# A shorter software pipeline (fewer rounds between its steps) in the table stage of the third graph layer

### What does this kernel compute?

```python
alpha = _segment_softmax(e, dst, n)
m = jax.ops.segment_sum(alpha[:, :, None] * z[src], dst, num_segments=n)
h1 = jax.nn.elu(m.reshape(n, HEADS * HID))
z2 = h1 @ W2.T
e2 = _leaky((z2 @ a2[:OUT_DIM])[src] + (z2 @ a2[OUT_DIM:])[dst])
alpha2 = _segment_softmax(e2, dst, n)
```

### What does the change do?

Each engine's loop over rounds keeps its steps and their order within a round. The distances between steps are shortened: on VectorE the subtraction and the addition run one round behind the minimum instead of two; on ScalarE the eviction of the transpose runs two rounds behind the exponential instead of three, and the copy of the product three rounds behind it instead of five; on TensorE the product runs two rounds behind (the transpose stays at one) instead of three. No buffer, operation or semaphore is added or taken away.

```diff
@@ z2_vector
-            for r in range(NB + 2):
-                if r >= 2:
-                    b = r - 2
+            for r in range(NB + 1):
+                if r >= 1:
+                    b = r - 1
                     u = t1[b % 3]
                     e.wait_ge(z_exp, b + 1)
                     e.tensor_scalar(u[:, :], u[:, :], -1.0, None, ALU.add).then_inc(*dv.up())
@@ z2_scalar
-            for r in range(NB + 5):
-                if r >= 5:
-                    b = r - 5
+            for r in range(NB + 3):
+                if r >= 3:
+                    b = r - 3
                     ps, o = banks[4 + b % 4], ro2[b % 4]
                     e.wait_ge(tab_ps, 2 * NB + b + 1)
                     if b >= 4:
                         e.wait_ge(tab_out[b % 4], tab_stored(2, b - 4))
                     e.activation(ADS[:, b:b + 1], ps[:, 257:258], ACT.Copy)
                     e.activation(o[:, 0:257], ps[:, 0:257], ACT.Copy).then_inc(tab_copied, 1)
-                if 3 <= r < NB + 3:
-                    b = r - 3
+                if 2 <= r < NB + 2:
+                    b = r - 2
                     e.wait_ge(z_tr, b + 1)
@@ z2_tensor
-            for r in range(NB + 3):
-                if r >= 3:
-                    b = r - 3
+            for r in range(NB + 2):
+                if r >= 2:
+                    b = r - 2
                     e.wait_ge(z_T, b + 1)
                     if b >= 4:
                         e.wait_ge(tab_copied, 2 * NB + b - 3)
```

### What does the profiler show before the change?

How to read it: one execution, slowest core, us unless ns; L and a number is a source line. 1 busy time by engine, 2 the same in 40 slices (tenths; PEclk the granted TensorE clock), 3 DMA queues, 4 the chain that set the end, 5 groups by cost and what they waited for, 6 DMA issues and landing times.

```text
span 5818.0 us, 75022 instructions
## 1 busy us (share of the span) xinstructions
PE 4087.1 (70%) x17699; PEld 2858.6 (49%) x17699; DVE 3487.9 (60%) x10013; ACT 3190.6 (55%) x7093; POOL 3281.7 (56%) x3443
## 2 busy tenths in 40 slices
PE   1987566667662597968887777646566656797998
PEld 1655444445442485646665565534444444333665
DVE  4367666666667535868787777755555555622111
ACT  0455566666662232568888887556666666433222
POOL 0013777777773744367777777467777777111222
PEclk9988787887886598978899888878878787898999
DMA  3094454544541344244444444344444444200110
GB/s 100 35 266 107 139 142 139 139 139 140 140 138 49 104 128 121 82 126 135 134 132 131 130 130 133 98 133 134 132 132 134 134 132 132 76 20 26 36 32 27
DMA packets 347490, 659.77 MB, mean 113 GB/s; under 512 B 78834, under 2 KB 196608, under 8 KB 346664
## 3 DMA queue, kind: packets, MB, share of 16 engines
q0 software_dynamic: 156336, 433.43, 27.1%
q1 hardware_dynamic: 190732, 221.55, 12.9%
HBM read 540.63 MB, written 115.42 MB: 113 GB/s over the span
## 4 chain that ended last, share of the span: by engine, by line
PE 24%; issue 14%; POOL 14%; DVE 9%; ACT 4%; DMA 4%; DVEq 1%; POOLq 0%; SPq 0%; ACTq 0%
POOL AR L953 9%; PE ps L1169 5%; PE ps L2534 3%; PE ps L2515 3%; DMA AR<-D_z,SRCI 3%; PE ps L2224 3%; PE ps L2021 2%; POOL AR L1620 2%; PE ps L2236 1%; POOL D_sx L1610 1%; DVE AR L1040 1%; DVE AR L1062 1%; PE ps L1132 1%; PE ps L2010 1%; ACT AR L1216 1%
## 5 line engine op out<-in xcount | busy, mean ns | idle before, releaser
L953 POOL DMA_INDIRECT AR<-D_z,SRCI x1856 | 1764.1, 951 | 712.3 <-issue 502.1
L1169 PE MATMUL ps<-AR 128*128 128x264 f32 (+2 forms) x5568 | 1758.1, 470 | 223.0 <-issue 112.3
L1169 PEld LDWEIGHTS ps<-AR 128*128 128x128 f32 x5568 | 1243.1, 234 | 529.6 <-issue 268.8
L953 POOL DMA_INDIRECT AR<-D_h,SRCI x928 | 894.9, 964 | 283.2 <-issue 245.3
L1216 ACT ACTIVATE AR<-iota_n,NREL 128x128 f32<-128x128 f32 x2784 | 881.2, 389 | 19.9 <-PE ps L1169 12.6
L1040 DVE TENSOR_TENSOR AR<-AR,ps 128x1024 f32<-128x1024 f32 x696 | 836.5, 1202 | 0.0
L1062 DVE TENSOR_TENSOR AR<-ps,AR 128x264 f32 (+2 forms) x1392 | 587.9, 422 | 161.7 <-DVE AR L1062 129.4
L1219 ACT ACTIVATE AR<-AR,ones 128x512 f32<-128x512 f32 x696 | 502.2, 722 | 22.6
L1140 PE MATMUL ps<-ident,AR 128*128 128x128 f32 (+2 forms) x174 | 61.4, 353 | 624.9 <-DVE AR L988 624.9
L986 DVE TENSOR_TENSOR AR<-AR 128x128 f32<-128x128 f32 (+2 forms) x174 | 49.0, 282 | 746.0 <-SPq L943 744.3
L1233 ACT ACTIVATE AR<-ps 128x128 f32<-128x128 f32 (+2 forms) x174 | 46.8, 269 | 707.9 <-PE ps L1140 703.0
(11 more groups left out here) (434 smaller groups left out, 7657.2 us busy)
## 6 DMA issues: line engine op xcount, KB each, us to landing
AR<-D_rel SPq DMA_DIRECT2D x348, 256.0 KB
D_sx<-AR SPq DMA_DIRECT2D x8, 6370.0 KB
AR<-D_z,SRCI POOLq DMA_INDIRECT x1856
AR<-D_h,SRCI POOLq DMA_INDIRECT x928
D_y<-AR SPq DMA_DIRECT2D x106, 128.0 KB, 1.7
AR<-in_L_ffn_Wd SPq DMA_DIRECT2D x8, 1024.0 KB, 12.4
AR<-D_mask SPq DMA_DIRECT2D x58, 128.0 KB
D_h<-AR SPq DMA_DIRECT2D x49, 132.0 KB, 1.7
```

What stands on the lines that cost most here:

```text
L953: e.indirect_dma_start(out=GV[:, u % 48, :], out_offset=None, in_=D_row[L.i], in_offset=bass.IndirectOffsetOnAxis(ap=SRCI[:, u:u + 1], axi ...
L1169: t = e.matmul(banks[n % 3][:, 0:YW], Sr[:, u % 8, :], GV[:, u % 48, :], start=(i == 0), stop=(i == 1))
```

### How long did it take before?

| | before |
|---|---|
| median of three runs | 5827.41 us |
| profiled execution, its own time | 5819.79 us |
| span of the profiled execution | 5818.0 us |
| PE busy | 4087.1 us (70%) |
| PE weight loads | 2858.6 us (49%) |
| VectorE (DVE) busy | 3487.9 us (60%) |
| ScalarE (ACT) busy | 3190.6 us (55%) |
| GpSimd (POOL) busy | 3281.7 us (56%) |
| mean granted clock of TensorE | 0.848 |

### Faster or slower?

Change in run time: +0.67%.

The changed kernel takes 5862.42 us, the median of five runs (5856.24 to 5872.83), against 5827.41 us before (5819.79 to 5834.86 in five runs), so 35 us more by the medians. The ratio, which takes in all 14 runs of the changed kernel, is 1.0067, with a 95% interval of 1.0053 to 1.0083: 39 us slower, between 31 and 48. That is small beside the kernel and clear of its scatter. The profiled execution has a span of 5859.8 us against 5818.0 us, so 41.8 us more.

A forecast was written before the change was run, and what follows sets the result against it. The prediction took VectorE, then TensorE, to bound the stage, and hand-off loops to slow it after the change. First blocks 4 us plus steady blocks 31 us, less 1 for the drain, gave +34 us: 5861 us, between 5845 and 5884.

The forecast's parts named there:

- What bounds the stage: Stage from 3728 to 3794 us: VectorE limits until about 3748 us, then TensorE, busy 10.00 us of 10, 1.09 us per block.
- The loop over the copy: ScalarE and TensorE: product, column copy, eviction, next product take 1.07 + 0.33 + 0.39 + 0.1 = 1.89 us per block, not 1.09.
- VectorE's loop: Subtraction right behind the minimum: at least 1.33 us, shorter than the first loop; adds about 0.5 us per block while GpSimd runs.
- The first part: First 20 us of the stage: some 8 blocks done instead of 10, costing two blocks at 1.9 us, or 4 us.
- The clock behind that: TensorE's full clock should hold at the slower pace; if it falls to half level, up to 30 us more.
- The drain: End of the stage: a shorter drain may return 1 or 2 us.
- The steady term: The other 39 blocks of the stage cost 0.8 us more each, or 31 us.
- The other side: Queues hide the hand-offs, TensorE stays the limit at 1.09 us per block, 5826 us; chance 0.05 for the same time.

### Why was the prediction right?

The main cause: the shorter distances make each block wait for the block before it. ScalarE reaches the eviction of a block's transpose only behind the copy of the previous block's product, which has just been started, and TensorE's next product waits for that eviction. The distance from product to product went from 1.09 to 1.95 us in the steady part, the stage from 65.2 to 104.3 us, and the kernel from 5827.41 to 5862.42 us. With only VectorE's distance put back the distance between products stayed at 1.95 us and the kernel took 5868.08 us; with ScalarE's and TensorE's put back together it fell to 1.44 us and the kernel took 5845.10 us. The prediction, 5861 us and between 5845 and 5884, named this loop.

- **What bounds the stage.** The prediction took TensorE to be the limit, busy 10.00 us of 10 at 1.09 us per block, behind a first part in which VectorE is the limit while GpSimd works. Its 56 matmul records in 10 us, six to a block, give 1.07 us; the products start 1.09 us apart (3752.86 and 3753.95 us). After the change TensorE is busy only 7.02 us of 10. Of the 0.86 us added to a block 0.59 us is its idle time; the rest is recorded as busy, as the product starts without its weights loaded ahead and nothing follows behind the transpose to overlap with it.
- **The loop over the copy.** From product to copy, eviction and next product it was put at 1.07 + 0.33 + 0.39 + 0.1 = 1.89 us and measures 1.95 us. The difference is mostly the first leg, 1.18 us instead of 1.07 (the last leg, eviction to product, is 0.04 us shorter than assumed): in the kernel before, TensorE's weight load ran 0.11 us ahead of the product it belongs to (3752.75 and 3752.86 us), after the change both start together, as both wait for the eviction, and the product's four passes take 1.14 us instead of 1.04. So the steady blocks cost 0.86 us more each, not 0.8.
- **VectorE's loop does not add in the steady part.** The prediction called the loop of minimum, exponential, subtraction and addition at least 1.33 us long and thus hidden behind the other. It put the three legs behind the subtraction's start at 0.29 us each, the time of one operation; they measure 0.33, 0.34 and 0.33 us (and the addition itself takes 0.43 us, not 0.29), so the loop is 1.44 us long. Shortened alone, it gave 5845.10 us for the kernel, about half of the loss; with it taken out of the full change the round stayed at 1.95 us. The longer loop sets the steady pace, the shorter ones cost nothing beside it.
- **What was missed: a second loop.** The prediction named one loop through ScalarE and TensorE. There are two. TensorE runs the next block's transpose behind the product, and the product of that next block waits for the eviction of this transpose; this loop is 1.84 us long. With the copy alone put back, the kernel still took 5856.90 us. This did not change the forecast, as the longer of the two is the one that was summed, but "put the copy back" would have been a poor remedy: it returned 6.4 of the 39.1 us of the stage.
- **The first part.** The prediction had the first 20 us do 8 blocks instead of 10, for 4 us. The traces give 4.4 us: the ninth product starts 20.5 us behind the stage's first minimum before (at 3748.49 us) and 24.9 us after (at 3757.71 us). But the way there was not as forecast. It assumed 2.5 us a block, set by VectorE, and a full clock. VectorE's minima do start 2.56 us apart (3740.04 and 3742.61 us), but the products start 2.98 us apart (3742.37, 3745.35, 3748.34 us), each taking 2.09 us, at a granted clock of 0.50, the lower of the two levels, until about 3752 us; in the kernel before the clock was already at 1.00 from 3738 us on. So here too the longer loop was the one through ScalarE and TensorE. With VectorE's loop put back the ninth product still starts 23.6 us behind the first minimum, 3.1 of the 4.4 us; with VectorE's loop shortened alone it is 24.4 us, 3.9 of them. The two do not add up. That the term came out at 4 us is in part luck; the counts were too high as well, 10 and 8 where 8 and 6 products had started after 20 us.
- **The clock behind that.** It was said to hold at the new pace, and in the steady part it did: 1.00 with TensorE busy 7.02 us of 10. The low clock of the first part had not been forecast.
- **The drain.** One or two us were to come back from fewer rounds. None did: from the last product's start to the last copy's start it is 1.1 us before (3792.00 to 3793.14 us) and 1.2 us after (3835.84 to 3837.08 us), and from the last minimum to the last copy 5.8 us before and 6.2 us after. There are fewer rounds, but each is longer.
- **The sum.** 4 + 31 - 1 = 34 us were forecast. The stage gives 4.4 us for the first eight products, 34.6 us for the forty behind them (78.1 us instead of 43.5) and 0.1 us at the end, 39.1 us. The steady term was sized 3 to 4 us too low and the drain 1 us. The medians differ by 35.0 us, but the means over all runs, 5866.9 us in 14 and 5827.9 us in 5, by 39.0 us as the stage does. So the forecast was about 5 us low, and that it lies 1 us beside the medians' difference is luck.
- **The other side.** That queues hide the hand-offs and the time stays at 5826 us did not happen: the three idle times of 0.59, 0.93 and 1.00 us repeat in every steady round.

The Trainium skill, Perfetto Trace Analysis, section Optimization Strategy, says to find the gaps on the engine that should be saturated and who ends them, and that the same gap repeating can mean too few buffers. The first half leads straight to the eviction here (0.59 us in every round). For the second the measurement decides: the rings of buffers are the same as before, where the gap was absent, and the gap comes and goes with the distances in rounds alone.

### What carries over to other kernels?

- In a software pipeline across engines that each run in program order, write down for every engine which instruction stands right ahead of the one that the next stage waits for, and close the loops. The pace is the longest of the loops and the fullest engine. One or two rounds more between two steps are what kept these loops (1.44, 1.84 and 1.95 us, all above TensorE's 1.09 us) from showing; they cost nothing measurable at the drain.
- Several loops may have nearly the same length. Undoing the part that seems guilty then returns little (0.11 us of 0.86 here), and a large wait on another engine (45.4 us) may be only what the pace leaves over. Put parts back one at a time and read the distance from round to round.
- When a change acts on 1% of the span, measure the stage in the trace: its length repeated between kernels of the same pace to 1.5 us (103.0, 104.3, 104.5 us), while the runs of one kernel scatter by 15 us.

### What did the runs show of the hardware?

The slower start of the stage had not been expected. With the same work per block, TensorE's clock came up from 0.50 to 1.00 about 20 us behind the stage's first minimum, where it had taken 10 us before. Until then the kernel before had been handed blocks about 2.0 us apart and the changed one 2.5 us apart and more; while the clock was at 0.50 the loop over ScalarE and TensorE was 2.98 us long, with TensorE busy 8.58 us of 10 at the low clock. In the traces of the experiments, one each, the clock came up 10 us behind the first minimum with TensorE's product put back alone, 16 us with VectorE's loop put back, 17 us with the copy put back, and 13 us with only VectorE's loop shortened.

A clock that has come up can fall again. With the product put back, and with only VectorE's loop shortened, it fell to 0.50 about 20 us behind the first minimum and stayed there for 3 to 4 us. In the 4 us before the fall TensorE had been busy 1.8 and 1.6 us. Why it fell in these two traces alone is not shown.

VectorE's minimum and subtraction took more than twice their time while GpSimd multiplied in SBUF. In the kernel after, in order of time:

```profile
3741.74 9.71 POOL L959 TENSOR_TENSOR AR<-AR 128x256 f32<-128x256 f32 x15
...
3748.91 0.71 DVE L2100 TENSOR_SCALAR AR<-AR 128x256 f32<-128x256 f32 x1 [0.48 <-ACT AR L2134]
3749.65 0.72 DVE L2104 SCALAR_TENSOR_TENSOR AR<-AR 128x256 f32<-128x256 f32 x1
...
3750.29 0.70 DVE L2107 TENSOR_SCALAR AR<-AR 128x256 f32<-128x256 f32 x1
...
3751.61 0.29 DVE L2100 TENSOR_SCALAR AR<-AR 128x256 f32<-128x256 f32 x1 [0.63 <-ACT AR L2134]
3751.94 0.43 DVE L2104 SCALAR_TENSOR_TENSOR AR<-AR 128x256 f32<-128x256 f32 x1
3752.28 0.29 DVE L2107 TENSOR_SCALAR AR<-AR 128x256 f32<-128x256 f32 x1
```

GpSimd's last multiplication of that stretch ends at 3741.74 + 9.71 = 3751.45 us, between the slow ones and the fast ones. It is not TensorE's clock: in the kernel before that was at 1.00 from 3738 us on, and the minimum still took 0.70 us at 3746.09 us and 0.28 us at 3748.08 us, with GpSimd's last multiplication ending at 3747.88 us. The Trainium skill, GPSIMD Engine Reference, section Key points, says that GpSimd shares its SBUF interfaces with VectorE and that they contend for VectorE instructions with two SBUF inputs or in a two-port mode. The trace agrees for the addition, which reads two SBUF tensors: 0.72 us against 0.43 us. The minimum, at 0.70 us against 0.29 us, reads one; the trace shows that it is slowed too, but not in which mode it ran.
